# The interpolation's sum in a piecewise-linear feed-forward, moved from TensorE to VectorE

## What was changed

The two matmuls of the sum go, with their tile `four` and its semaphore and the two PSUM banks. VectorE does the sum instead, in place in `part`, in one operation right behind the product of the same chunk, which it waits for by a semaphore. The rounding reads `part` in SBUF instead of the PSUM bank.

```diff
--- before.py
+++ after.py
@@ -2464,16 +2464,14 @@
     hb, u, X = (sb(n, [P, 2, GT]) for n in ("phb", "pu", "pX"))
     grid = sb("pgrid", [P, 1])
     rest, G0, G1, part, h = (sb(n, [P, N, GT]) for n in ("prest", "pG0", "pG1", "ppart", "ph"))
-    four = sb("pfour", [P, P])
     y, y_grid = sb("py", [P, G, D]), sb("py_grid", [P, G, D])
-    h_bank, y_bank, o_bank, xt_bank = c.bank[0:2], c.bank[2:4], (c.bank[4], c.bank[7]), c.bank[6]
+    h_bank, o_bank, xt_bank = c.bank[0:2], (c.bank[4], c.bank[7]), c.bank[6]
     w_in, shift_set = c.ahead.piecewise_in, sem("shift_set")
     xh_ready, xt_done, xT_ready, xT_split = c.given()
 
     H_done, hb_ready, u_ready, X_ready, rest_ready = (
         sem(n) for n in ("H_done", "hb_ready", "u_ready", "X_ready", "rest_ready"))
-    knots, diff_ready, part_ready, y_done, four_set = (
-        sem(n) for n in ("knots", "diff_ready", "part_ready", "y_done", "four_set"))
+    knots, diff_ready, part_ready, y_done = (sem(n) for n in ("knots", "diff_ready", "part_ready", "y_done"))
     h_ready, O_done, out_read = (sem(n) for n in ("h_ready", "O_done", "out_read"))
     y_rounded, x_done = sem("y_rounded"), sem("x_done")
 
@@ -2498,7 +2496,6 @@
         pe.sem_inc(*y_done.add(N))
         pe.sem_inc(*O_done.add(N))
         pe.wait_ge(*w_in.at(64))
-        pe.wait_ge(*four_set.at(1))
 
         def hidden(i, n, slot):
             if n == 0:
@@ -2506,14 +2503,6 @@
             pe.wait_ge(*hb_ready.at(i * N + n + 1))
             nc.tensor.matmul(h_bank[n % 2][:, :], w1[:, n * P:(n + 1) * P], c.xT[slot][:, :],
                              start=True, stop=True).then_inc(*H_done.add())
-
-        def interpolate(i, n):
-            e = i * N + n
-            pe.wait_ge(*h_ready.at(e + 1))
-            pe.wait_ge(*part_ready.at(e + 1))
-            nc.tensor.matmul(y_bank[n % 2][:, :], c.ident[:, :], G0[:, n, :], start=True, stop=False)
-            nc.tensor.matmul(y_bank[n % 2][:, :], four[:, :], part[:, n, :], start=False, stop=True)\
-                .then_inc(*y_done.add())
 
         def output(i, n, slot):
             pe.wait_ge(*h_ready.at(i * N + n + 3))
@@ -2533,8 +2522,6 @@
                     hidden(i + 1, n + 2 - N, 1 - slot)
                 if n == 1 and i + 1 < NG:
                     transpose_group(nc, pe, c, xt_bank, i + 1, xh_ready, xt_done)
-                if n >= LAG - 1 or not first:
-                    interpolate(*before(i, n, LAG - 1))
                 if n >= LAG or not first:
                     output(*before(i, n, LAG), slot if n >= LAG else 1 - slot)
 
@@ -2544,13 +2531,10 @@
         sweep(group)
         for n in range(N - LAG, N):
             output(NG - 1, n, 1)
-            if n + 1 < N:
-                interpolate(NG - 1, n + 1)
             if n == N - 2:
                 transpose_group(nc, pe, c, xt_bank, NG, xh_ready, xt_done)
 
     def scalar(act):
-        nc.scalar.activation(four[:, :], c.ident[:, :], ACT.Copy, scale=4.0).then_inc(*four_set.add())
         act.wait_ge(*shift_set.at(3))
         act.wait_ge(*w_in.at(64))
 
@@ -2623,11 +2607,14 @@
             dve.wait_ge(*rest_ready.at(i * N + n + 1))
             dve.wait_ge(*diff_ready.at(i * N + n + 1))
             nc.vector.tensor_tensor(part[:, n, :], rest[:, n, :], G1[:, n, :], ALU.mult).then_inc(*part_ready.add())
+            dve.wait_ge(*part_ready.at(i * N + n + 1))
+            nc.vector.scalar_tensor_tensor(out=part[:, n, :], in0=part[:, n, :], scalar=4.0, in1=G0[:, n, :],
+                                           op0=ALU.mult, op1=ALU.add).then_inc(*y_done.add())
 
         def rounded(i, n):
             dve.wait_ge(*y_done.at(i * N + n + N + 1))
             dve.wait_ge(*O_done.at(i * N + n + 1))
-            nc.vector.tensor_scalar(h[:, n, :], y_bank[n % 2][:, :], GRID, GRID, ALU.add, ALU.subtract)\
+            nc.vector.tensor_scalar(h[:, n, :], part[:, n, :], GRID, GRID, ALU.add, ALU.subtract)\
                 .then_inc(*h_ready.add())
 
         def add_bias(i, slot):
```

## What the kernel has to compute

```python
def float2fix(x, mantissa_bits):
    s = jnp.float32(2.0 ** mantissa_bits)
    q = jnp.round(x * s) / s
    return x + jax.lax.stop_gradient(q - x)

def pwlin_gelu_basic(x, mantissa_bits_in, mantissa_bits_out):
    xq = float2fix(x, mantissa_bits_in)
    y = jnp.interp(xq, _PWL_X, _PWL_Y)          # 33 breakpoints on [-4, 4]
    y = jnp.where(xq > 4.0, xq, jnp.where(xq < -4.0, jnp.float32(0.0), y))
    return float2fix(y, mantissa_bits_out)
...
h = jnp.einsum('bsd,df->bsf', x, w1) + b1        # 128 -> 512
h = float2fix(h, MANT_BITS)
h = pwlin_gelu_basic(h, MANT_BITS, MANT_BITS)
h = float2fix(h, MANT_BITS)
out = jnp.einsum('bsf,fd->bsd', h, w2) + b2      # 512 -> 128
return float2fix(out, MANT_BITS)
```

## Where the time went without the edit

| | |
|---|---|
| time, median of 3 runs | 573.61 us (573.01 to 584.38) |
| the profiled execution: time, span of its slowest core | 578.08 us, 576.5 us |
| spans of its 8 cores | 566.9 to 576.5 us |
| busy share of the span: TensorE matmul (PE), weight load (PEld) | 88%, 70% |
| busy share: VectorE (DVE), ScalarE (ACT), GpSimd (POOL) | 72%, 51%, 34% |

### Its profile

One profiled execution on the slowest core, in us unless ns is written; L12 is line 12 of the kernel. 1 busy time (PEld: TensorE's weight loads), 2 busy tenths in 40 slices (PEclk: granted clock), 3 DMA queues, 4 the chain that ended last, 5 costly groups with the idle time before them and its releaser, 6 DMA issues. The chain is left out here.

```text
span 576.5 us, 12144 instructions; the slowest of 8 cores (566.9 to 576.5 us)
## 1 busy us (share of the span) xinstructions
PE 506.6 (88%) x4964; PEld 404.0 (70%) x4964; DVE 417.7 (72%) x864; ACT 296.0 (51%) x491; POOL 196.0 (34%) x148
## 2 busy tenths in 40 slices
PE   4797679999588798998899999798999987987997
PEld 4575569989467685456688877586687876765785
DVE  4689895674995655995876487677887779787663
ACT  3443253463486635943657554372567553535543
POOL 0244111425478602520132212143124313254553
PEclk9979889999867879896899999997999999999899
DMA  8500014000000000002000000401500000000000
GB/s 247 170 1 1 1 29 142 2 1 1 1 0 2 2 2 0 0 2 79 5 2 3 2 2 1 128 1 59 180 2 2 1 3 2 2 1 1 1 18 18
DMA packets 6932, 16.10 MB, mean 28 GB/s; under 512 B 1823, under 2 KB 3295, under 8 KB 6622
## 3 DMA queue, kind: packets, MB, share of 16 engines
q1 hardware_dynamic: 6878, 15.34, 8.9%
HBM read 14.81 MB, written 0.52 MB: 27 GB/s over the span
## 5 line engine op out<-in xcount | busy, mean ns | idle before, releaser
L1096 POOL TENSOR_TENSOR probL<-probL,invL 128x1024 f32<-128x1024 f32 x16 | 30.4, 1902 | 140.5 <-DVE invL L1391 140.5
L2187 POOL TENSOR_TENSOR h_loM<-hM,h_hiM 126x512 fp32r<-126x512 f32 x28 | 36.3, 1299 | 44.6 <-ACT h_hiM L2312 44.5
L1338 ACT ACTIVATE projL<-bank 128x512 f32<-128x512 f32 x64 | 38.0, 598 | 23.3 <-PE bank L354 11.2
L1497 POOL TENSOR_TENSOR k_masked<-k_stack,ahead_second 96x512 fp32r<-96x512 f32 x29 | 33.2, 1173 | 14.0 <-DVE k_stack L1779 13.9
L1997 ACT ACTIVATE hM<-bank,ahead_scales 128x512 f32<-128x512 f32 x36 | 23.1, 685 | 27.0 <-PE bank L354 27.0
L1944 PEld LDWEIGHTS bank<-w2T,hM 128*128 128x128 f32 x288 | 34.5, 191 | 3.4 <-ACT hM L1997 1.4
L1232 PE MATMUL bank<-probTL,valuesL 64*64 64x64 f32 x1024 | 36.7, 222 | 0.2
L1232 PEld LDWEIGHTS bank<-probTL,valuesL 64*64 64x64 f32 x1024 | 32.9, 134 | 5.3 <-issue 1.1
L1944 PE MATMUL bank<-w2T,hM 128*128 128x128 f32 x288 | 35.2, 276 | 1.0 <-ACT hM L1997 1.0
L1926 POOL TENSOR_TENSOR accM<-accM,partM 128x512 f32<-128x512 f32 x16 | 20.7, 1294 | 36.1 <-DVE partM L2018 35.8
L1267 ACT ACTIVATE headT_hiL<-bank 128x512 fp32r<-128x512 f32 x32 | 17.4, 596 | 28.5 <-PE bank L1232 28.5
(11 more groups left out here) (315 smaller groups left out, 1535.2 us busy)
## 6 DMA issues: line engine op xcount, KB each, us to landing
ahead_second<-in_L0w SPq DMA_DIRECT2D x2, 1152.0 KB, 13.2
ahead_second<-in_L3gate SPq DMA_DIRECT2D x1, 882.0 KB
ahead_second<-in_L3up SPq DMA_DIRECT2D x1, 882.0 KB
ahead_second<-in_L3down SPq DMA_DIRECT2D x1, 882.0 KB
ahead_second<-in_L3owner SPq DMA_DIRECT2D x1, 661.5 KB
x<-in_x SPq DMA_DIRECT2D x2, 256.0 KB, 5.8
wqL<-in_L0wq SPq DMA_DIRECT2D x1, 512.0 KB, 4.5
woL<-in_L0wo SPq DMA_DIRECT2D x1, 512.0 KB, 8.0
```

The costliest lines, as they stand in the source:

```text
L1096: nc.gpsimd.tensor_tensor(segments(prob[:, n % 2, :]), segments(prob[:, n % 2, :]), per_segment(inv[:, n % 2, :]), ALU.mult).then_inc(*pro ...
L1338: nc.scalar.activation(proj[:, u, :], bank[f"P{u}"][:, :], ACT.Copy, scale=scale if u % 2 == 0 else 1.0).then_inc(*P_kept.add())
L1497: engine.tensor_tensor(k_masked[:, n % 4, :, h, :], segments(k_stack[:, n % 2, :].bitcast(F32)), band_mask[0:ROWS, h:h + 1].unsqueeze(2).t ...
L2187: nc.gpsimd.tensor_tensor(h_lo[:, a % SLOTS, :], h[:, a % 3, :], h_hi[:, a % SLOTS, :].bitcast(F32), ALU.subtract).then_inc(*lo_ready.add())
```

## Timing with the edit

Slower: a run takes 1.0% more time than it did.

The kernel became slower. The first timing gave 579.17 us (median of 4 runs, 578.38 to 596.47) against 573.61 us, a ratio of 1.0104 (95% interval 1.0072 to 1.0135). Timed again, beside more runs of before, the ratio was 1.0047 (1.0015 to 1.0080). The two intervals overlap at 1.0072 to 1.0080, some 4.1 to 4.6 us. Only undisturbed runs, in which neither die was slowed as a whole, enter the ratios and means here, and in the first timing that leaves two of four runs of before (573.01 and 573.61 us; the others took 583.98 and 584.38 us, the median of the four is 578.8 us). The profiled execution of before, 578.08 us, lies well above those two, so the first ratio is less certain than its interval says.

The account below looks back on a forecast made before the run. The prediction took VectorE's stream in program order to bound the stage: 3.4 us more for sums less faster roundings, plus 0.6 us for GpSimd collisions, gave 573.6 + 4.0 = 577.6 us, range 574.2 to 581.5 us.

Parts of the forecast that it names:

- VectorE's program order sets the stage: In the stage of the change: VectorE waits almost nowhere, so its stream in program order sets the stage's length.
- relieving TensorE gives nothing while VectorE grows: In the stage: taking 18.3 us of matmuls off TensorE, one of two full engines, gains nothing while VectorE grows.
- The idea that TensorE really sets the pace: Rival, in the stage's chunks: without TensorE's sum they run at ScalarE's pace, 0.1 to 0.5 us less each, about 571.5 us.
- The sum of VectorE's operations: On VectorE in the stage: eight sums at 0.68 us, rounding down from 0.68 to 0.42 us, 3.4 us more.
- new collisions with GpSimd's subtraction: On VectorE: sum or rounding, now both on SBUF, meet a GpSimd subtraction; estimated 0 to 2.5 us, 0.6 taken.
- idle time ahead of the rounding: On VectorE in the stage: 0.8 us of idling before the rounding, of which TensorE's sum ends 0.2 us.
- All of it lies on the path: 573.6 + 4.0 = 577.6 us: Final step, whole kernel: all of VectorE's added time in the stage lengthens the kernel, from 573.6 to 577.6 us.
- the upper end of the range: Whole kernel: 581.5 us, also holding a TensorE clock below the 1.00 of the middle when TensorE has gaps.

## Review

### Why the prediction was right in direction and cause, and off in size

The main cause of the slowdown is VectorE's stream: eight sums of 128 x 512 on the engine that sets the stage. From the first grid value to the split of the next attention's input the stage takes 3.75 us longer (39.12 to 42.87 us, on cores near the median; 3.9 us on the mean of eight). With the sum left out it takes 37.05 us, and with the sum on VectorE and idle matmuls of the old size put back on TensorE it stays at 42.92 us.

- That VectorE's program order sets the stage, and that relieving TensorE gives nothing while VectorE grows: shown by those two runs. The idea that TensorE really sets the pace and the kernel would gain from its relief fell: with the sum on VectorE the matmuls cost no more than 0.05 us. It held a little only without any sum, where they cost 0.3 to 1.8 us.
- The sum of VectorE's operations: forecast at 0.68 us for a sum and 0.42 us for the rounding out of SBUF, together 3.4 us more; undisturbed they took 0.69 and 0.42 us. For new collisions with GpSimd's subtraction 0.6 us was taken. The waits inside VectorE's operations, counted on the slowest cores as eight times the mean less the undisturbed time, went from about 6.1 us (distance 4.3, product 1.1, knot 0.8) to 7.4 us (knot 5.4, sum 1.0, rounding 1.1), so this term was 1.3 us. Against that 0.8 us of idle time ahead of the rounding went away, on the slowest core, which the forecast had seen and not credited. The two misses nearly cancel: 4.0 us forecast, 3.75 us measured. That the sum came so close is in part luck.
- The step that failed is the last one, "All of it lies on the path: 573.6 + 4.0 = 577.6 us": the sum ended with VectorE's stream and held no term for TensorE's clock, which stood only in the upper end of the range. TensorE, emptied by the change, was granted 0.50 instead of 1.00 late in the stage, and the next attention set off 0.48 us later; with the idle matmuls put back that came back (2.44 to 1.96 us). The step also took its start, 573.6 us, for a firm number. The run gave 579.17 us, 5.6 us above that start, where 4.0 us were forecast; but the start rests on two runs that agree, while later runs of the same kernel took 575.0 us (mean of 22) and 577.1 us (mean of 17), single ones 571.6 to 580.7 us. That spread is more than twice the change that was forecast.
- So the rest of the difference in the first timing is put down to the scatter of the times and not to the change. The same pair timed with more runs lay 0.47% apart (interval 0.15 to 0.80%), about 2.7 us, instead of 1.04%: there the 4.0 us were too much. The work behind the stage, equal in all kernels, took 308.5 to 314.9 us by core and execution, the longer the lower TensorE's mean clock there (0.99 to 0.95). A lasting cost of some 2 us behind a stage at low clock, which the first timing suggested, was tried and fell: without a sum and with the same gaps on TensorE the kernel took 0.9942 of the time before.

What stays open: the mean span of the cores grew by 5.0 us (569.5 to 574.5 us), of which the stage (3.9 us on the mean of the cores) and the later start of the next attention (0.5 us) explain 4.4 us. With the idle matmuls put back it grew by 4.8 us on the same chip, of which the stage explains 3.9 us. Both rests, 0.6 and 0.9 us, have an uncertainty of about 0.4 us; as the second shows without the lower clock in the stage, that clock is no likely cause of it.

### What to carry to other kernels

Where two engines were both full, as here, work taken from the one and given to the other lengthened the stage by about what the receiver gained; ask for the receiver's program order, not for the sum of busy times. Here an operation on VectorE had to be priced by its undisturbed time plus the waits for GpSimd, which moved to whichever operation met the subtraction next. Before a difference of half a per cent on eight cores is explained, time both kernels with more runs: equal work behind the stage differed by 6.4 us, 1.1% of the time, between cores and executions with different granted clocks.

### What the runs showed of the hardware

The wait for GpSimd is not tied to operations with two inputs: the knot, one SBUF input, took 1.49 us instead of 0.42 us where the subtraction had begun first. The rounding out of PSUM was not held up: all eight took 0.68 to 0.69 us. Timeline of before, slowest core:

```profile
248.26 1.50 POOL L2492 TENSOR_TENSOR pG<-pG 128x512 f32<-128x512 f32 x1 [0.78 <-ACT pG L2576]
...
248.55 0.68 DVE L2630 TENSOR_SCALAR ph<-bank 128x512 f32<-128x512 f32 x1
```

It begins 0.29 us into the subtraction and takes its usual 0.68 us. Reading SBUF instead made the rounding faster, 0.42 us, and open to that wait: in the kernel after, one of the eight, begun 0.40 us into a subtraction of 1.61 us, took 1.50 us.

The Trainium skill, page "SBUF — State Buffer", section "SBUF: two separate sides", says that VectorE and GpSimd share a pair of ports as an exclusive lock, which a VectorE operation takes in a two-port mode or with two SBUF inputs. The traces agree: the knot's 1.07 us of waiting is most of the subtraction's 1.33 us, and the rounding out of PSUM does not wait. The Trainium skill, page "VectorE: DVE Perf Modes", section "Why PSUM operands drop a tier", says that a PSUM operand bars the two-port mode. That agrees with 0.68 us out of PSUM and 0.42 us out of SBUF.
